# A decoder layer: three quads to one accumulator, maxima added on TensorE, key scores seven steps behind

## The edit

Maxima: `nmq` now holds a unit's parts in the full layout of the stack, with zeros elsewhere. TensorE copies the stacked queries into bank 7 (a product with the identity, 512 columns) and adds the turned maxima onto them with four products of 128 columns; ScalarE copies all 128 x 512 back into `qst`. `nmp` and its eight DMAs are gone, and the key scores wait for ScalarE's copy. Values: the columns of `vaug` are read in windows shifted by 0, 9 and 18, so that quads 0, 1 and 2 of a batch accumulate side by side in one bank; quad 3 has one of its own. So there are 4 copies to `oq` and 4 turns instead of 8, each followed by one reciprocal and two products. Key scores follow the row scores by 7 steps, and the last step is 42 instead of 43. The first key scores no longer wait for the residual of self-attention, and 7 of the filling products of `keep_clock` are left out.

```diff
-LAG2 = 8
+LAG2 = 7
...
+SHIFT = HD2 + 1
+VAT = 2 * SHIFT
+CLOSES = (2, 3, 6, 7)
...
-        vaug = sb("vaug", [P, B * NKT, H2, 32])
+        vaug = sb("vaug", [P, B * NKT, H2 + 1, 32])
...
-        nmq = sb("nmq", [P, 2, 2, 2, HD2, 2], bf16)
-        nmp = sb("nmp", [4 * HD2, 2, S], bf16)
+        nmq = sb("nmq", [P, 2, 2, 2, 2, HD2, SLOTS], bf16)
...
-        turned_at = lambda g: (g - LAG2 - LAGV - 4) // 4 if g >= LAG2 + LAGV + 4 and (g - LAG2 - LAGV) % 4 == 0 else None
+        def turned_at(g):
+            for u in CLOSES:
+                if g == 4 * u + LAG2 + LAGV + (4 if u == UNITS - 1 else 5):
+                    return u
+            return None
+        group = {u: k for k, u in enumerate(CLOSES)}
+        slot = lambda u: u % QUADS % 3
+        opens = lambda u: u % QUADS in (0, 3)
...
-        chunk_at = {**{FFN_FROM + n: n for n in range(8)}, **{40: 8, 41: 9, 43: 10}}
+        chunk_at = {**{FFN_FROM + n: n for n in range(8)}, **{40: 8, 41: 9, 42: 10}}
...
-            def stack_maxima(u):
-                b, quad = unit(u)
-                sp.wait_ge(m7_read, use["maxima", u] + 1)
-                sp.dma_start(qst[TERMS:P:SLOTS, 2 * quad:2 * quad + 2, b, :], nmp[:, u % 2, :]).then_inc(d_nm[u], 16)
-
             stack_keys(0, range(NPAIR))
             stack_queries(0, range(NPAIR))
-            stack_keys(1, range(0, 4))
-            stack_maxima(0)
-            stack_keys(1, range(4, NPAIR))
-            stack_maxima(1)
-            stack_queries(1, range(0, 2))
-            stack_maxima(2)
-            stack_queries(1, range(2, 6))
-            stack_maxima(3)
-            stack_queries(1, range(6, NPAIR))
-            for u in range(4, UNITS):
-                stack_maxima(u)
+            stack_keys(1, range(NPAIR))
+            stack_queries(1, range(NPAIR))
...
+            part = lambda t: nmq[:, k, :, :, :, t, TERMS]
+            nc.gpsimd.tensor_copy(part(0), m).then_inc(pchain, 1)
...
-            nc.gpsimd.tensor_tensor(nmq[:, k, :, :, 2, :], nmr[:, :, :, :], nmq[:, k, :, :, 1, :], ALU.subtract).then_inc(nmq_ready, 1)
+            nc.gpsimd.tensor_tensor(part(2), nmr[:, :, :, :], part(1), ALU.subtract).then_inc(nmq_ready, 1)
...
-                if u >= 2:
-                    act.wait_ge(m7_full, use["outputs", u - 2] + 1)
-                nc.scalar.activation(oq[:, u % 2, :], ps[:, 6, 0:S], ACT.Copy).then_inc(oq_ready, 1)
+                if group[u] >= 2:
+                    act.wait_ge(m7_full, use["outputs", CLOSES[group[u] - 2]] + 1)
+                nc.scalar.activation(oq[:, group[u] % 2, :], ps[:, 6, 0:S], ACT.Copy).then_inc(oq_ready, 1)
...
             def max_rows(u):
 
                 act.wait_ge(m7_full, use["maxima", u] + 1)
-                if u >= 2:
-                    act.wait_ge(d_nm[u - 2], 16)
-                nc.scalar.activation(nmp[:, u % 2, :], ps[0:4 * HD2, M7, 0:S], ACT.Copy).then_inc(m7_read, 1)
+                b, quad = unit(u)
+                nc.scalar.activation(qst[:, 2 * quad:2 * quad + 2, b, :], psb(M7).rearrange("p (g q) -> p g q", g=2), ACT.Copy).then_inc(m7_read, 1)
...
+                if g >= LAG2 + LAGV and (g - LAG2 - LAGV) % 4 == 3 and (g - LAG2 - LAGV) // 4 in CLOSES:
...
+                first, n = (0, 3) if slot(u) else (3, 1)
                 dve.wait_ge(m7_full, use["outputs", u] + 1)
                 o = ps[:, M7, 0:S].rearrange("p (i k c) -> p i k c", i=2, c=32)
-                link(nc.vector.reciprocal(rs2[:, 2 * b:2 * b + 2, 4 * quad:4 * quad + 4], o[:, :, :, HD2]))
-                nc.vector.tensor_tensor(o2[:, 2 * b:2 * b + 2, 32 * quad:32 * quad + 32].rearrange("p i (k d) -> p i k d", d=HD2),
-                                        o[:, :, :, 0:HD2],
-                                        rs2[:, 2 * b:2 * b + 2, 4 * quad:4 * quad + 4].unsqueeze(3).to_broadcast([P, 2, 4, HD2]),
-                                        ALU.mult).then_inc(m7_read, 1)
+                r = rs2[:, 2 * b:2 * b + 2, 4 * first:4 * (first + n)].rearrange("p i (q k) -> p i k q", k=4)
+                link(nc.vector.reciprocal(r, o[:, :, :, HD2:SHIFT * n:SHIFT]))
+                for i in range(2):
+                    nc.vector.tensor_tensor(o2[:, 2 * b + i, 32 * first:32 * (first + n)].rearrange("p (q k d) -> p k q d", k=4, d=HD2),
+                                            o[:, i, :, 0:SHIFT * n].rearrange("p k (q c) -> p k q c", c=SHIFT)[:, :, :, 0:HD2],
+                                            r[:, i, :, :].unsqueeze(3).to_broadcast([P, 4, n, HD2]), ALU.mult).then_inc(m7_read if i else o2_half, 1)
...
                 if kind == "maxima":
                     pe.wait_ge(nmq_ready, b + 1)
-                    last = [mm(ps[0:4 * HD2, M7, j * P:(j + 1) * P], nmq[:, b % 2, j, :, :, :].rearrange("p s j g -> p (s j g)"), identb,
-                               start=True, stop=True) for j in two][-1]
+                    bb, quad = unit(b)
+                    mm(psb(M7), identb, qst[:, 2 * quad:2 * quad + 2, bb, :], start=True, stop=False)
+                    for gg in two:
+                        for j in two:
+                            last = mm(ps[:, M7, gg * S + j * P:gg * S + (j + 1) * P], nmq[:, b % 2, j, gg, :, :, :].rearrange("p s j t -> p (s j t)"), identb,
+                                      start=False, stop=(gg == 1 and j == 1))
                 if kind == "outputs":
-                    pe.wait_ge(oq_ready, b + 1)
-                    last = [nc.tensor.transpose(at(j), oq[:, b % 2, j * P:(j + 1) * P], identf) for j in two][-1]
+                    pe.wait_ge(oq_ready, group[b] + 1)
+                    last = [nc.tensor.transpose(at(j), oq[:, group[b] % 2, j * P:(j + 1) * P], identf) for j in two][-1]
                 if kind == "o2T":
+                    pe.wait_ge(o2_half, 2 * (b + 1))
...
-                    pe.wait_ge(x1_ready, B)
...
-                    pe.wait_ge(d_nm[(g - LAG2) // 4], 16)
+                    pe.wait_ge(m7_read, use["maxima", (g - LAG2) // 4] + 1)
...
-                b, quad = unit(g // 4)
+                u = g // 4
+                b, quad = unit(u)
                 step = g % 4
-                if step == 0 and g >= 4:
-                    pe.wait_ge(oq_ready, g // 4)
+                if g == 0:
+                    pe.wait_ge(x1_ready, B)
+                if step == 0 and opens(u) and u:
+                    pe.wait_ge(oq_ready, sum(c < u for c in CLOSES))
                 if quad == 0 and step == 0:
                     pe.wait_ge(vaug_ready, b + 1)
                 pe.wait_ge(p2_ready, 2 * g + 2)
+                v = vaug[:, b * NKT + step, :, :].rearrange("p h c -> p (h c)")
                 for k in range(4):
-                    last = mm(ps[32 * k:32 * k + 32, 6, 0:S], vaug[:, b * NKT + step, 4 * quad + k, :], pT2[:, g % RING, k, :],
-                              start=(step == 0), stop=(step == NKT - 1))
+                    at = 32 * (4 * quad + k) + VAT - SHIFT * slot(u)
+                    last = mm(ps[32 * k:32 * k + 32, 6, 0:S], v[:, at:at + 32], pT2[:, g % RING, k, :],
+                              start=(step == 0 and opens(u)), stop=(step == NKT - 1 and u in CLOSES))
                 last.then_inc(pv_step, 1)
...
-                if g == LAG2:
+                if g == LAG2 + 1:
                     pe.wait_ge(x1_ready, B)
-                if LAG2 <= g < LAG2 + LAGV:
                     keep_clock(6, 2)
```

More of the change, by code:

```diff
@@ L176, in build @@
         d_qst = [sem(f"d_qst{k}") for k in range(B * NPAIR)]
-        d_nm = [sem(f"d_nm{u}") for u in range(UNITS)]
         d_out = sem("d_out")
@@ L199, in build @@
         nmq_ready = sem("nmq_ready")
-        m7_full, m7_read = sem("m7_full"), sem("m7_read")
+        m7_full, m7_read, o2_half = sem("m7_full"), sem("m7_read"), sem("o2_half")
         st_ps, p2_ready = sem("st_ps"), sem("p2_ready")
@@ L303, in split_max @@
             b, quad = unit(u)
-            m = m2[:, 2 * b:2 * b + 2, 4 * quad:4 * quad + 4].rearrange("p i (g s) -> p i s g", s=2)
+            m = m2[:, 2 * b:2 * b + 2, 4 * quad:4 * quad + 4].rearrange("p i (g s) -> p i g s", s=2)
             k = u % 2
@@ L310, in split_max @@
                 pool.wait_ge(m7_full, use["maxima", u - 2] + 1)
-            nc.gpsimd.tensor_copy(nmq[:, k, :, :, 0, :], m).then_inc(pchain, 1)
+            part = lambda t: nmq[:, k, :, :, :, t, TERMS]
+            nc.gpsimd.tensor_copy(part(0), m).then_inc(pchain, 1)
             pool.wait_ge(pchain, 3 * u + 1)
-            nc.gpsimd.tensor_tensor(nmr[:, :, :, :], m, nmq[:, k, :, :, 0, :], ALU.subtract).then_inc(pchain, 1)
+            nc.gpsimd.tensor_tensor(nmr[:, :, :, :], m, part(0), ALU.subtract).then_inc(pchain, 1)
             pool.wait_ge(pchain, 3 * u + 2)
-            nc.gpsimd.tensor_copy(nmq[:, k, :, :, 1, :], nmr[:, :, :, :]).then_inc(pchain, 1)
+            nc.gpsimd.tensor_copy(part(1), nmr[:, :, :, :]).then_inc(pchain, 1)
             pool.wait_ge(pchain, 3 * u + 3)
```

(12 more changed lines are left out.)

## What the kernel has to compute

```python
    x = x + _L0_attn_ref(_layernorm(x), ...)          # 8 heads, window of 32
    x = x + _L0_xattn_ref(_layernorm(x), ctx, ctx, Wq, Wk, Wv, Wo)
    x = x + _L0_ffn_ref(_layernorm(x), ...)           # router, top 2 of 8 experts, 128 -> 2*256 -> 128

def _L0_xattn_ref(q, k, v, Wq, Wk, Wv, Wo):           # 16 heads of 8
    ...
    scores = jnp.einsum('bhqd,bhkd->bhqk', qh, kh) / jnp.sqrt(jnp.float32(d))
    p = jax.nn.softmax(scores, axis=-1)
    attn = jnp.einsum('bhqk,bhkd->bhqd', p, vh)
    ...
    return attn @ Wo.T
```

## The kernel as it stood

| | |
|---|---|
| median of three runs | 144.63 us |
| the profiled execution | 144.38 us, span 142.6 us |
| TensorE busy | 126.4 us (89%) |
| VectorE busy | 112.9 us (79%) |
| ScalarE busy | 81.3 us (57%) |
| GpSimd busy | 43.8 us (31%) |
| granted TensorE clock | 9 tenths or more in all 40 slices |
| chain that ended last | TensorE 57%, VectorE 14%, DMA 13%, ScalarE 7%; the DMA `qst<-nmp` alone 8% |

### Its profile

How to read it: one execution, slowest core, us unless ns; L and a number is a source line. 1 busy time by engine, 2 the same in 40 slices (tenths; PEclk the granted TensorE clock), 3 DMA queues, 4 the chain that set the end, 5 groups by cost and what they waited for, 6 DMA issues and landing times.

```text
span 142.6 us, 3213 instructions
## 1 busy us (share of the span) xinstructions
PE 126.4 (89%) x1143; PEld 76.6 (54%) x1143; DVE 112.9 (79%) x283; ACT 81.3 (57%) x179; POOL 43.8 (31%) x84
## 2 busy tenths in 40 slices
PE   4999888698878998996998999999979999699991
PEld 1356666343223334342453455556768899389991
DVE  6458797879999898996999598564859986997783
ACT  3035713841138897885887689784564763366530
POOL 8351002017230202112021225342444665264540
PEclk9999999999999999999999999999999999999999
DMA  4999607855671034200000000000000000010001
GB/s 124 350 332 367 165 5 106 166 95 80 127 141 36 0 55 67 39 11 1 5 0 12 0 5 0 5 0 0 5 0 0 5 0 0 0 37 5 2 0 37
DMA packets 8255, 8.49 MB, mean 60 GB/s; under 512 B 808, under 2 KB 6320, under 8 KB 8240
## 3 DMA queue, kind: packets, MB, share of 16 engines
q1 hardware_dynamic: 7952, 7.47, 22.7%
q10 hardware_dynamic: 288, 0.82, 1.6%
HBM read 4.75 MB, written 0.26 MB: 35 GB/s over the span
## 4 chain that ended last, share of the span: by engine, by line
PE 57%; DVE 14%; DMA 13%; ACT 7%; issue 5%; POOL 2%; SPq 0%; DVEq 0%; ACTq 0%; POOLq 0%
PE ps L1110 10%; PE ps L1113 9%; PE ps L1095 9%; DMA qst<-nmp 8%; PE ps L1134 8%; PE ps L1052 5%; PE ps L1068 4%; ACT pT L496 3%; DMA xs<-x 3%; DVE xbo L807 2%; DMA qst<-qparts 2%; DVE m L815 2%; PE ps L911 2%; PE ps L933 1%; DVE big L636 1%
## 5 line engine op out<-in xcount | busy, mean ns | idle before, releaser
L815 DVE TENSOR_REDUCE m<-ps 128x2 f32<-128x1024 f32 x32 | 38.0, 1219 | 3.1 <-PE ps L1052 2.9
L496 ACT ACTIVATE pT<-ps 128x512 f32<-128x512 f32 x64 | 34.5, 590 | 9.1 <-PE ps L1068 8.7
L534 ACT ACTIVATE big<-ps,bup 128x256 f32<-128x256 f32 x32 | 15.1, 470 | 13.3 <-PE ps L1113 12.8
L1052 PE MATMUL ps<-kst,qst 64*128 64x512 bf16 x64 | 18.1, 382 | 3.7 <-DMA qst<-nmp 3.1
L1095 PE MATMUL ps<-pT,vaug 128*32 128x256 f32 x256 | 20.4, 391 | 0.0
L1110 PE MATMUL ps<-xnT,wexp 128*128 128x256 f32 x64 | 20.1, 396 | 0.3 <-DVE big L766 0.3
L1068 PE MATMUL ps<-qst,kst 64*128 64x256 bf16 x128 | 18.9, 273 | 0.4 <-ACT pT L496 0.2
L1113 PE MATMUL ps<-xnT,wexp 128*128 128x256 f32 x64 | 19.0, 379 | 0.0
L336 POOL TENSOR_TENSOR big<-big 128x256 f32<-128x256 f32 x19 | 13.9, 732 | 16.1 <-DVE big L769 6.4
L766 DVE TENSOR_SCALAR big<-ps,w 128x256 f32<-128x256 f32 x32 | 15.3, 479 | 3.0 <-PE ps L1110 2.8
L769 DVE TENSOR_SCALAR big<-big 128x256 f32<-128x256 f32 x32 | 11.0, 345 | 8.1 <-ACT big L534 7.9
(11 more groups left out here) (138 smaller groups left out, 163.8 us busy)
## 6 DMA issues: line engine op xcount, KB each, us to landing
wexp<-gu SPq DMA_DIRECT2D x1, 2048.0 KB, 11.4
kst<-kparts SPq DMA_DIRECT2D x16, 128.0 KB, 3.2
qst<-qparts SPq DMA_DIRECT2D x16, 64.0 KB, 2.4
ctx_sb<-ctxT ACTq DMA_DIRECT2D x1, 512.0 KB, 4.8
w<-pack SPq DMA_DIRECT2D x1, 412.0 KB, 5.6
w<-pack ACTq DMA_DIRECT2D x1, 290.0 KB, 3.5
xs<-x SPq DMA_DIRECT2D x2, 128.0 KB, 4.2
out<-xbo SPq DMA_DIRECT2D x2, 128.0 KB, 1.9
```

What stands on the lines that cost most here:

```text
L496: nc.scalar.activation(pT2[:, g % RING, 1 - k:4:2, :], psb(4 + k).rearrange("p (j q) -> p j q", j=2), ACT.Exp, scale=float(HD2) ** -0.5).t ...
L534: nc.scalar.activation(u1[:, n % 2, :], ps[:, 2 + n % 2, 0:S], ACT.Identity, bias=bias_u).then_inc(u1_ready, 1)
L815: nc.vector.tensor_reduce(m2[:, qt, 2 * pair:2 * pair + 2], ps[:, s2_bank(g):s2_bank(g) + 2, :], AX.X, ALU.max, negate=True).then_inc(m2_r ...
L1052: last = mm(psb(s2_bank(g) + s), qst[half, pair, b, qt * P:(qt + 1) * P], kst[half, pair, b * SK:(b + 1) * SK], start=True, stop=True)
```

## Measured

Change in run time: -0.87%.

| | median us | runs | ratio to the kernel before, same session |
|---|---|---|---|
| before | 143.93 | 20 | 1 |
| changed | 142.52 (142.01 to 143.56) | 20 | 0.9913 (0.9893 to 0.9932) |

The changed kernel is 1.41 us faster, 0.9%. The profiled execution took 143.56 us, span 141.8 us; TensorE is busy 128.2 us of it (90%), VectorE 112.7, ScalarE 83.0, GpSimd 45.0.

What follows compares the result with a forecast made beforehand. It took VectorE, TensorE and ScalarE as nearly full during row scores, TensorE alone as pace-setter from 79 to 97 us; 3.1 + 0.9 - 1.7 leaves 2.3 us gain, plus about 0.5: 141.8 us, between 139.2 and 144.2.

Steps and rivals of the forecast that it cites:

- the case called likeliest: Whole kernel: faster by over 1%, chance 0.72, against 0.18 for within 1% and 0.10 for slower by over 1%.
- The DMA's waits, 3.1 us, are on the path: Row scores: TensorE stood 3.1 us in three waits for the DMA of the maxima; the change takes those away.
- The added products cost 4.5 us, 1 us of it hidden: Maxima: five products a unit instead of two, 0.85 us for 0.28, 4.5 us in eight units; some 1 us hidden under VectorE.
- Four turns less save 1.8 us, and the bank's copy 0.5: Outputs: four turns of two 300 ns products go, about 1.8 us; most units' values skip the bank's copy, about 0.5 us.
- One step of lag is worth 0.9 us: One step of key scores and weighted values leaves the full stretch for one with filling products, 0.9 us counted.
- The strongest way to the other side: Stacked queries: copy stands behind exponentials, key scores wait; added products and copy bare in eight units, 8 x 0.7 us, 147 us.

## Review

### Why the forecast held, and why the gain was half of it

The main cause first: the changed kernel is 1.41 us faster (143.93 to 142.52) because key scores and values run one step nearer to the row scores, so that one step less of them is left for the stretch in which TensorE never waits (with the lag alone put back the kernel took 143.64 us, 1.1 more) and, less surely, because three quads share an accumulator (with eight accumulators put back it took 143.02 us, 0.5 more). The new way of the maxima brings nothing: with it alone the kernel took 144.08 us, against 144.01 for the kernel before. Forecast were 141.8 us and 2.8 us of gain; the direction and the range held, the size did not. The range, up to 144.2 us, would have held with no gain at all, and the case called likeliest, faster by over 1% (chance 0.72), did not come: the ratio was 0.9913, which lies within 1% (0.18).

- *The DMA's waits, 3.1 us, are on the path.* Mostly. With the DMAs and their waits left out of the kernel before, the row scores took 43.8 us from first to last start instead of 45.9: 2.1 us. The other 1.0 us was slack that the next wait takes up, TensorE's for VectorE's row maxima (0.2 us before, 1.2 then). The transfer of 16 KB took 1.7 to 3.3 us from issue to landing, median 2.3, after the products that turn the maxima and a copy of 0.36 us; so two steps of 1.4 us (45.9 / 32), the distance between those products and the unit's key scores, were a little too short in some units and enough in others. The lines are of the trace of before, the first from the view of the tile `nmp`:

```profile
DMA to landing us min/median/max: 1.7/2.3/3.3
```

```profile
qst<-qparts SPq DMA_DIRECT2D x16, 64.0 KB, 2.4
...
qst<-nmp SPq DMA_DIRECT2D x8, 16.0 KB, 2.3
```

  The Trainium skill, page "DMA: Bandwidth & Descriptors", section "Rules for kernel authors", says that transfers under 64 KB pay mostly overhead; the trace agrees, since 16 KB took a median of 2.3 us where `qst<-qparts` brought 64 KB in 2.4.
- *The added products cost 4.5 us, 1 us of it hidden.* Too much, because busy time over count charges each product nearly as if it stood alone: 0.85 us for a unit's five, where the block took 0.55. The timeline of the changed kernel shows one unit's block (start, duration, engine, line):

```profile
57.64 0.39 PE L997 MATMUL ps<-qst,msk 128*128 128x512 bf16 x1
...
57.87 0.39 PE L1000 MATMUL ps<-msk,nmq 128*128 128x128 bf16 x4
...
58.19 0.39 PE L1053 MATMUL ps<-kst,qst 64*128 64x512 bf16 x1
...
58.29 0.60 ACT L506 ACTIVATE qst<-ps 128x512 bf16<-128x512 f32 x1 [0.46 <-PE ps L1000]
...
58.79 2.22 ACT L491 ACTIVATE pT<-ps 128x512 f32<-128x512 f32 x4
...
59.92 0.39 PE L1068 MATMUL ps<-qst,kst 64*128 64x256 bf16 x2
```

  From 57.64 to 58.19 is 0.55 us for five products; the two before took 0.21, in the trace of before:

```profile
61.68 0.28 PE L1000 MATMUL ps<-msk,nmq 128*32 128x128 bf16 x2
...
61.89 0.39 PE L1052 MATMUL ps<-kst,qst 64*128 64x512 bf16 x1
```

  With ScalarE's copy, 0.60 us instead of 0.36, the new way costs as much as the waits were worth: the row scores take 43.8 us with neither the DMA nor the new way, and 45.9 with either. The four small products alone account for 1.65 us (142.52 to 140.87 without them), the copy, which the sum left out, for about 0.5 (142.03 with 16 of its 512 columns).
- *Four turns less save 1.8 us, and the bank's copy 0.5*: the outputs of three quads are turned at once, and most values need not wait until their bank is copied out. This is the term that failed. The 1.8 us of busy time did go (1.3 us are left of 3.1 from 31 to 97 us), but the kernel gained only 0.5 us for turns and bank's copy together (143.02 us with eight accumulators, 142.52 with four), or 0.3 us by the traces from the last row score to the end, and nothing clear in the row scores (46.0 and 45.9 us). There TensorE now waits for ScalarE's exponentials where it had turned outputs: its weight loads for key scores wait 3.1 us instead of 2.1. The work had stood in front of a wait, and the wait grew by about as much as the work shrank.
- *One step of lag is worth 0.9 us.* Right, and for the reason given: 1.06 and 1.12 us in two pairs of kernels that differ only in the lag and what goes with it (the 7 filling products, the places of the last chunk and of the turns), and 1.1 us from the last row score to the end of the span in both pairs of traces. TensorE is busy all 18.00 us of the stretch from 79 to 97 us, and the step that left it was gained whole.
- *The strongest way to the other side*, products and copy bare in all eight units at 8 x 0.7 = 5.6 us, came about in part: the four products and the copy cost 2.2 us. Key scores follow the products a step later, and that step hides most of the copy (0.5 us of 8 x 0.60).

So the forecast's sum, 3.1 for the waits + 0.9 for the lag - 1.7 for the added products (4.5 less 1.0 hidden and 1.8 for the turns) + 0.5 for the bank's copy, should have read, in the runs' numbers, 2.1 - 2.2 for the maxima, 1.1 for the lag and 0.5 for the accumulators: 1.5 us. Errors of opposite sign met in it: the waits were counted 1.0 us too high and the accumulators 1.8 (2.3 for 0.5), the new way of the maxima 1.3 too dear (3.5 for 2.2) and the lag 0.2 too low. That the forecast missed by no more than 1.3 us is in part luck.

Still open: the share of the accumulators, 0.44 to 0.50 us by medians and 0.3 by traces, is smaller than the intervals of the runs that show it; the filling products were not left out by themselves, and their part in the lag's 1.1 us is not shown to be nothing; and whether more banks for key scores would turn the freed time of TensorE into gain was not tried.

### What to carry to other kernels

Price a wait by leaving it out, not by its length: 3.1 us of waiting were worth 2.1, because TensorE then waited 1.0 us longer for the row maxima. Before counting work taken off a busy engine as gain, look at what that engine does next: if it then waits for another's result, the work may have been free, as most of the turns were here; in a stretch where it never waits, as from 79 to 97 us here, it can be gained whole. A DMA round trip replaced by products and a copy on engines that are nearly full can cost just what it saves.

### What the runs showed of the hardware

TensorE's clock dipped in the profiled execution of the changed kernel, ahead of the row scores. The page's slices of 3.5 us, then the stretch from 22 to 25 us, whose column before the last two is the mean granted clock:

```profile
PEclk9999995999999999999999999999999999999999
```

```profile
22.00:25.00 3.00, 3.00 (x17) 3.00 (x17) 2.02 (x9) 0.60 (x1) 0.73 (x1) 0.60 0.83 139
```

A clock of 0.60 in the mean means that it stood mostly at the lower of its two levels, 1.2 GHz; products of 128 x 128 fp32 took 421 ns there, others of the same group 275. The first row score began at 31.6 us, and at 31.8 in the one other profiled execution with such a dip (the kernel with one product for the maxima); in the six without it, at 30.5 to 30.9. Three of the twenty runs of the changed kernel show a mean clock of 0.988, with 143.38 to 143.56 us, and the median is 142.52; so the dip is no part of the difference that was explained. It does not come from the change: 5 of 25 later runs of the kernel before show 0.985 to 0.988. From 15 to 21 us, ahead of the dip, TensorE was busy 5.12 of 6 us, and 5.13 in the profiled execution of the kernel before, which runs the same instructions there and shows no dip: what brought it on is open.
